# Own rows of the second attention layer come from a slot-ordered copy, and both kinds of scores leave PSUM apart

## The diff under test

`index_phase` also stores `joins` (1 where the next slot has the same destination) and keeps `is_last` (1 in the last slot of a destination). The first attention layer multiplies the norm's scale by `is_last` and also stores its rows in slot order to `own_rows`, one plain DMA per group. The second loads its own rows from there with one plain DMA per group in place of four indirect gathers. Such rows are zero unless they are the last of their destination, so the own scores are spread to the other slots by a reversed scan over `joins`; the score at the end of each group is computed once, ahead of the loop. ScalarE copies own and other scores out of PSUM apart, and VectorE scans and adds them. The gathered rows have four slots in place of eight, the results `y` eight in place of four, and the division writes into `y`, without `r`.

```diff
@@ -414,6 +414,8 @@
...
+            dve.tensor_copy(joins[0:half, :, :], nextT[0:half, :, :]).then_inc(joined, 1)
+            dve.wait_ge(joined, 1)
@@ -421,6 +423,7 @@
...
+                dve.tensor_scalar(side["is_last"][:, h * half:(h + 1) * half], turn2[:, h, 0:half], FAR, None, ALU.is_lt)
@@ -2090,7 +2095,13 @@
...
                              .to_broadcast([H, ROWS + 1])).then_inc(keyed[t.slot(2)], 16)
-            weave(sp, [stage(0, load)])
+
+            def store_own(t):
+                sp.wait_ge(s("y_done"), t.g + 1)
+                sp.dma_start(edge_rows(c.own_dram, t.g), y[:, t.slot(4), :, :]).then_inc(kept[t.slot(4)], 16)
+            weave(sp, [stage(0, load), stage(10, store_own)])
+            for v in range(4):
+                sp.wait_ge(kept[v], len(range(v, GROUPS, 4)) * 16)
@@ -2303,6 +2315,7 @@
...
                     dve.wait_ge(s("y_done"), t.g - 1)
+                chained("only_last", dve.tensor_tensor(rs[:, u, :], rs[:, u, :], side["is_last"][:, bass.ds(t.g * K4, K4)], ALU.mult), t.g)
                 row_shift(dve, off[:, u, :], mv[:, u], rs[:, u, :], s, "b", t.g)
@@ -2675,16 +2688,19 @@
...
-        xs, xd = sb("xs", [P, 8, K4, D]), sb("xd", [P, 8, K4, D])
-        at, at_last = sb("at", [P, 4, 2, K4], I32), sb("at_last", [P, 4, K4], I32)
-        keys, cuts = sb("keys", [P, 2, ROWS]), sb("cuts", [H, 2, ROWS + 1])
+        xs, xd = sb("xs", [P, 4, K4, D]), sb("xd", [P, 8, K4, D])
+        at, at_last = sb("at", [P, 4, K4], I32), sb("at_last", [P, 4, K4], I32)
+        keys, cuts, joins = sb("keys", [P, 2, ROWS]), sb("cuts", [H, 2, ROWS + 1]), sb("joins", [H, 2, ROWS])
+        end_key, end_at, end_row = sb("end_key", [GROUPS, 2]), sb("end_at", [GROUPS, 1], I32), sb("end_row", [GROUPS, D])
+        end_T, end_score, own_score = sb("end_T", [P, 2, GROUPS]), sb("end_score", [H, GROUPS]), sb("own_score", [H, ROWS])
+        own_raw = sb("own_raw", [H, 2, ROWS])
...
-        den, r, y = sb("den", [P, K4, H]), sb("r", [P, 2, K4, D]), sb("y", [P, 4, K4, D])
+        den, y = sb("den", [P, K4, H]), sb("y", [P, 8, K4, D])
@@ -2705,29 +2721,31 @@
...
             def gather(t):
-                u, v = t.slot(4), t.slot(8)
+                u = t.slot(4)
                 pool.wait_ge(s("at"), t.g + 1)
-                if not t.early(8):
-                    pool.wait_ge(s("msg"), t.g - 7)
+                if not t.early(4):
+                    pool.wait_ge(s("msg"), t.g - 3)
                     pool.sem_inc(s("issuing"), 1)
-                    pool.wait_ge(s("summed"), t.g - 7)
+                    pool.wait_ge(s("xT0"), t.g - 3)
                 pool.sem_inc(s("issuing"), 1)
-                for to, kind, got in ((xs[:, v], OTHER, got_s[v]), (xd[:, v], OWN, got_d[v])):
-                    for k in range(K4):
-                        pool.indirect_dma_start(to[:, k, :], None, c.x3_dram[:, :],
-                                                bass.IndirectOffsetOnAxis(ap=at[:, u, kind, k:k + 1], axis=0)).then_inc(got, 16)
+                for k in range(K4):
+                    pool.indirect_dma_start(xs[:, u, k, :], None, c.x3_dram[:, :],
+                                            bass.IndirectOffsetOnAxis(ap=at[:, u, k:k + 1], axis=0)).then_inc(got_s[u], 16)
             def scatter(t):
-                v = t.slot(4)
+                v = t.slot(8)
                 pool.wait_ge(s("at_last"), t.g + 1)
...
                 for k in range(K4):
-                    pool.indirect_dma_start(c.out[:, :], bass.IndirectOffsetOnAxis(ap=at_last[:, v, k:k + 1], axis=0),
+                    pool.indirect_dma_start(c.out[:, :], bass.IndirectOffsetOnAxis(ap=at_last[:, t.slot(4), k:k + 1], axis=0),
                                             y[:, v, k, :], None, bounds_check=N - 1, oob_is_err=False).then_inc(sent[v], 16)
+            pool.wait_ge(s("end_at"), 1)
+            pool.indirect_dma_start(end_row[:, :], None, c.x3_dram[:, :], bass.IndirectOffsetOnAxis(ap=end_at[:, 0:1], axis=0))\
+                .then_inc(s("end_row"), 16)
             weave(pool, [stage(0, gather), stage(9, scatter)])
-            for v in range(4):
-                pool.wait_ge(sent[v], len(range(v, GROUPS, 4)) * 16 * K4)
+            for v in range(8):
+                pool.wait_ge(sent[v], len(range(v, GROUPS, 8)) * 16 * K4)
@@ -2737,14 +2755,23 @@
...
                              .to_broadcast([H, ROWS + 1])).then_inc(keyed[t.slot(2)], 16)
-            weave(sp, [stage(0, load)])
+                sp.dma_start(joins[0:H, t.slot(2), :], side["joins"][bass.ds(t.g * ROWS, ROWS)].rearrange("(o n) -> o n", o=1)
+                             .to_broadcast([H, ROWS])).then_inc(keyed[t.slot(2)], 16)
+
+            def load_own(t):
+                if not t.early(8):
+                    sp.wait_ge(s("summed"), t.g - 7)
+                sp.dma_start(xd[:, t.slot(8), :, :], edge_rows(c.own_dram, t.g)).then_inc(got_d[t.slot(8)], 16)
+            sp.dma_start(end_key[:, :], side["keys"][1:EP + 1].rearrange("(g r) -> g r", r=ROWS)[:, ROWS - 2:ROWS]).then_inc(s("end_key"), 16)
+            weave(sp, [stage(0, load_own), stage(0, load)])
...
                 x, got = ((xs, got_s), (xd, got_d))[n]
-                v = t.slot(8)
-                pe.wait_ge(got[v], (t.turn(8) + 1) * 16 * K4)
+                slots = (4, 8)[n]
+                v = t.slot(slots)
+                pe.wait_ge(got[v], (t.turn(slots) + 1) * 16 * (K4, 1)[n])
                 pe.wait_ge(s(f"xT_sb{n}"), t.g)
@@ -2789,16 +2828,15 @@
...
                 if not t.early(4):
-                    b = t.back(4)
-                    act.wait_ge(got_s[b.slot(8)], (b.turn(8) + 1) * 16 * K4)
-                    act.wait_ge(got_d[b.slot(8)], (b.turn(8) + 1) * 16 * K4)
-                act.activation(at[:, t.slot(4), :, :], side["index"][:, bass.ds(t.g, 1), 0:2, :].rearrange("p o n k -> p (o n) k"),
+                    act.wait_ge(got_s[t.slot(4)], t.turn(4) * 16 * K4)
+                act.activation(at[:, t.slot(4), :], side["index"][:, bass.ds(t.g, 1), OTHER, :].rearrange("p o k -> p (o k)"),
                                ACT.Copy).then_inc(s("at"), 1)
...
                 if not t.early(4):
-                    act.wait_ge(sent[u], t.turn(4) * 16 * K4)
+                    b = t.back(4)
+                    act.wait_ge(sent[b.slot(8)], (b.turn(8) + 1) * 16 * K4)
                 act.activation(at_last[:, u, :], side["index"][:, bass.ds(t.g, 1), LAST, :].rearrange("p o k -> p (o k)"), ACT.Copy)\
@@ -2831,8 +2877,9 @@
...
-                v, u = t.slot(4), t.slot(2)
+                v, u = t.slot(8), t.slot(2)
...
+            ends()
@@ -2876,7 +2934,7 @@
...
-                dve.wait_ge(keyed[u], 32 * (t.turn(2) + 1))
+                dve.wait_ge(keyed[u], 48 * (t.turn(2) + 1))
@@ -2918,6 +2977,9 @@
...
+            dve.wait_ge(s("end_key"), 16)
+            dve.tensor_scalar(end_at[:, :], end_key[:, 1:2], float(N - 1), None, ALU.min).then_inc(s("end_at"), 1)
+            dve.wait_ge(s("end_score"), 1)
```

More of the change, by code:

```diff
@@ L387, in index_phase @@
         keyed, turned, keyedT, stored = c.sem(name + "keyed"), c.sem(name + "turned"), c.sem(name + "keyedT"), c.sem(name + "stored")
-        cuts = c.sb(name + "cuts", [P, 2, P], ctx=ctx)
+        cuts, joins, joined = c.sb(name + "cuts", [P, 2, P], ctx=ctx), c.sb(name + "joins", [P, 2, P], ctx=ctx), c.sem(name + "joined")
         loaded, marked, back = c.sem(name + "loaded"), c.sem(name + "marked"), c.sem(name + "ix_back")
@@ L446, in _ @@
             sp.dma_start(side["cuts"][0:1].rearrange("(o n) -> o n", o=1), sentinels[0:1, 0:1]).then_inc(stored, 16)
-            sp.wait_ge(stored, 80)
+            sp.wait_ge(joined, 1)
+            sp.dma_start(side["joins"][:].rearrange("(h t p) -> t h p", h=2, p=P), joins[0:half, :, :]).then_inc(stored, 16)
+            sp.wait_ge(stored, 96)
 def boundary_phase(c, name, side):
@@ L2049, in attention_two @@
         got_s, sent = ([s(f"{n}{u}") for u in range(4)] for n in ("got_s", "sent"))
-        got_d = [s(f"got_d{u}") for u in range(8)]
+        got_d, kept = [s(f"got_d{u}") for u in range(8)], [s(f"kept{u}") for u in range(4)]
         split = lambda v: v.rearrange("p k (h d) -> p k h d", h=H)
@@ L2291, in finish @@
                     dve.wait_ge(sent[v], t.turn(4) * 16 * K4)
+                    dve.wait_ge(kept[v], t.turn(4) * 16)
                 dve.wait_ge(s("rn"), t.g + 1)
@@ L2696, in attention_three @@
         keyed = [s(f"keyed{u}") for u in range(2)]
-        sent = [s(f"sent{u}") for u in range(4)]
-        got_s, got_d = ([s(f"{n}{u}") for u in range(8)] for n in ("got_s", "got_d"))
+        sent, got_s = ([s(f"{n}{u}") for u in range(m)] for n, m in (("sent", 8), ("got_s", 4)))
+        got_d = [s(f"got_d{u}") for u in range(8)]
         split = lambda v: v.rearrange("p k (d h) -> p k d h", h=H)
@@ L2757, in scores @@
                 pe.wait_ge(s("e_raw"), t.g)
-                for i, (n, f) in enumerate((n, f) for n in range(2) for f in range(2)):
```

(58 more changed lines are left out.)

## The program it belongs to

```python
s_u = x @ W_u.T + b_u
s_v = x @ W_v.T
e = s_u[src] + s_v[dst]
e = jnp.where(e >= 0, e, 0.2 * e)
m = jax.ops.segment_max(e, dst, num_segments=n_nodes)
e_exp = jnp.exp(e - m[dst])
denom = jax.ops.segment_sum(e_exp, dst, num_segments=n_nodes)
probs = e_exp / denom[dst]
xh = x.reshape(n_nodes, head_dim, num_heads)
msg = xh[src] * probs[:, None, :]
out = jax.ops.segment_sum(msg, dst, num_segments=n_nodes)
...
x = _layernorm(x + _L3_gnn_ref(x, L3_gnn_W_u, L3_gnn_b_u, L3_gnn_W_v, src, dst), axis=-1)
```

## The kernel as it stood

| what | value |
|---|---|
| median of 3 runs | 6241.22 us (6239.69 to 6245.32) |
| the profiled execution's own time | 6257.55 us |
| its span in the profile | 6255.8 us |
| TensorE matmul busy | 4133.4 us, 66% |
| VectorE busy | 4512.4 us, 72% |
| ScalarE busy | 2886.4 us, 46% |
| GpSimd busy | 4319.2 us, 69% |
| mean granted TensorE clock | 0.772 of full speed |

### Its profile

How to read it: one execution, slowest core, us unless ns; L and a number is a source line. 1 busy time by engine, 2 the same in 40 slices (tenths; PEclk the granted TensorE clock), 3 DMA queues, 4 the chain that set the end, 5 groups by cost and what they waited for, 6 DMA issues and landing times. The chain is left out here.

```text
span 6255.8 us, 85634 instructions
## 1 busy us (share of the span) xinstructions
PE 4133.4 (66%) x17854; PEld 2728.7 (44%) x17854; DVE 4512.4 (72%) x15647; ACT 2886.4 (46%) x7039; POOL 4319.2 (69%) x3928
## 2 busy tenths in 40 slices
PE   5569776435888866575322258788487777587876
PEld 3347454224666644364211135555254444243443
DVE  8868776875766767697433358888688888587776
ACT  1246365432333326465222258888444444344443
POOL 3767364665777767576888857666777777577775
PEclk8789997557999988798655579989755555688786
DMA  2543346985444438565666658888644444233332
GB/s 72 148 84 67 62 134 142 315 308 122 136 137 133 135 86 242 168 173 150 163 147 139 140 188 338 327 311 327 251 135 140 135 134 126 74 110 106 109 108 64
DMA packets 762286, 998.88 MB, mean 160 GB/s; under 512 B 353701, under 2 KB 561775, under 8 KB 749436
## 3 DMA queue, kind: packets, MB, share of 16 engines
q1 hardware_dynamic: 581916, 647.65, 32.6%
q0 software_dynamic: 180064, 348.06, 20.3%
HBM read 571.34 MB, written 480.27 MB: 168 GB/s over the span
## 5 line engine op out<-in xcount | busy, mean ns | idle before, releaser
L1601 PE MATMUL l_acc<-l_x,l_same 128*128 128x256 f32 x1200 | 411.2, 503 | 583.3 <-DMA l_x<-h_rows,l_at 487.0
L1601 PEld LDWEIGHTS l_acc<-l_x,l_same 128*128 128x128 f32 x1200 | 290.5, 254 | 679.5 <-issue 266.3
L1526 POOL DMA_INDIRECT l_x<-h_rows,l_at x400 | 443.5, 1109 | 131.6 <-issue 118.3
L760 PE MATMUL so_rank<-so_hot,ltri 128*128 128x256 bf16 x800 | 269.2, 336 | 336.7 <-DVE so_hot L658 331.1
L2015 PE MATMUL n_prod<-wg,n_xT 128*128 128x264 f32 x1568 | 489.1, 438 | 0.0
L1912 POOL TENSOR_SCALAR n_h<-n_rec 128x1024 f32<-128x1024 f32 x98 | 271.2, 2768 | 269.9 <-ACT n_rec L1954 269.8
L1536 POOL DMA_INDIRECT a_rows<-l_h,l_at_last x200 | 321.5, 1608 | 60.9 <-issue 59.7
L1689 DVE SCALAR_TENSOR_TENSOR l_square<-l_total 128x256 f32<-128x256 f32 x600 | 219.6, 421 | 191.4 <-ACT l_total L1647 191.4
L1647 ACT ACTIVATE l_total<-l_acc 128x1024 f32<-128x1024 f32 x150 | 153.1, 1021 | 437.9 <-PE l_acc L1601 437.2
L788 POOL DMA_INDIRECT s_sorted<-so_rows,so_at x200 | 204.6, 1023 | 192.3 <-DVE so_at L719 130.8
L2015 PEld LDWEIGHTS n_prod<-wg,n_xT 128*128 128x128 f32 x1568 | 284.4, 202 | 84.2 <-issue 8.5
(11 more groups left out here) (449 smaller groups left out, 14374.4 us busy)
## 6 DMA issues: line engine op xcount, KB each, us to landing
x_rows<-n_rec SPq DMA_DIRECT2D x98, 1056.0 KB
h_rows<-l_h SPq DMA_DIRECT2D x100, 512.0 KB
l_old<-h_rows SPq DMA_DIRECT2D x100, 512.0 KB
n_x<-x_in SPq DMA_DIRECT2D x98, 512.0 KB, 5.4
a_rows<-n_y SPq DMA_DIRECT2D x98, 512.0 KB, 5.1
n_x<-a_rows SPq DMA_DIRECT2D x98, 512.0 KB
x_rows<-n_x SPq DMA_DIRECT2D x98, 512.0 KB
out<-n_y SPq DMA_DIRECT2D x98, 512.0 KB
```

Source lines behind the costliest of these rows:

```text
L760: pe.matmul(out, c.ltri[:, :], sh.hot2[:, t.slot(2) * K4 + k, :], start=True, stop=False)
L1526: pool.indirect_dma_start(x[:, u, k, :], None, table[:, :], bass.IndirectOffsetOnAxis(ap=at[:, u, k:k + 1], axis=0), bounds_check=rows - 1 ...
L1601: last = pe.matmul(acc[:, t.slot(accs), k, :], same[:, t.slot(4), k, :], x[:, t.slot(4), k, :], start=True, stop=True)
```

## On the chip

Change in run time: +0.66%.

The changed kernel took 6283.93 us (median of 4 runs, 6279.13 to 6287.55) against 6241.9 us before on the same chip: a ratio of 1.0066, 95% interval 1.0049 to 1.0084. It is 42 us slower. The forecast was 6203 us, in the range 6168 to 6240.

The account below looks back on a forecast made before the run. GpSimd's indirect DMAs were taken to bound the second attention layer at 16.0 us a group. 6241 us, less 60 saved there, plus 22 paid back, gave 6203 us, range 6168 to 6240.

Parts of the forecast that it names:

- GpSimd was the limit: Second attention layer: GpSimd, never waiting, takes 16.0 us a group; four gathers removed take away 5.1 us, leaving 10.9 us.
- VectorE's work is 13.9 us a group, now the longest: Second layer: VectorE's 12.0 us a group plus 1.9 us for an added scan and addition, 13.9 us, becomes longest.
- Some 0.9 us of waits, so 14.8 us a group: Second layer: VectorE waits of 0.9 us a group make 14.8 us in place of 16.0, 60 us saved.
- The first layer pays 15 us, the index phases 3: First attention layer: 8 us for last-row flag multiplication, 7 us for waits and added stores; index phases perhaps 3 us more.
- The group ends cost 4 us net: Ahead of the second layer's first gather: serial chain computing group-end scores, 4 us net, since the pipeline then fills faster.
- a ring through the four slots: Second layer: gathers wait for messages four groups back; at 15.9 us a group, 5 us saved, 6258 us; chance of slower 0.10.

## Review

### Why the prediction was wrong

The change takes four of GpSimd's twelve indirect DMAs a group out of the second attention layer and adds 2.0 us of work a group to VectorE. The forecast was 6203 us, 38 us faster; it took 6283.9 us, 42 us slower (ratio 1.0066).

**The main cause** is a ring through the fixed lists of TensorE and VectorE, which the forecast did not have. TensorE hands the softmax weights back behind an accumulation that waits for VectorE's carry (the running sum that one group passes to the next), and behind the turning of gathered rows; VectorE makes the next carry only behind the messages, which need the weights. Moving that one stage ahead of the accumulation, with all work, slots and DMAs as in the change, took the kernel to 0.9981 of before, 53 us below the change, and the group from 16.47 to 15.36 us. Without the added VectorE work (own part left out of the scores) the same move was worth 120 us (1.0038 to 0.9845). The ring is longer than VectorE's own list only in the groups in which TensorE had a lower clock, as shown further down; TensorE's clock alone, with the order as it was, was not put back by any run.

**GpSimd was the limit: right for 400 us of trace, and not enough.** It had no wait over 0.3 us before, and with eight issues it had room (busy 77% before, 52% after). But with the four issues taken away the ring was the next limit, not far below the 16.0 us a group. With eight slots and without the added work neither engine gives a reason for the pace: VectorE's list takes 13.0 us, GpSimd's eight issues 11.6 us, and a group still took 15.42 us.

**"VectorE's work is 13.9 us a group, now the longest": right in kind, too small.** I took the busy share of one stretch (75% of 16.0 us). The list without waits took 15.02 us in the changed kernel, 14.3 us busy and 0.7 us of short gaps, and 13.0 us without the added work. Before, the average was 15.63 us a group, not 16.0: the first nine intervals took 11.9 to 15.2 us, and TensorE waited for no gathered row there. So even a perfect overlap had 0.6 us a group to win, 30 us, and not 60.

**"Some 0.9 us of waits, so 14.8 us a group": this is the step that failed.** The measured group is 16.47 us, 1.67 us more than forecast. VectorE was busy 14.3 us of it, 0.4 more than forecast, and idle 2.2 us in place of 0.9: 0.7 us in the short gaps and 1.45 us waiting. The ring is 1.1 us of that (16.47 less 15.36). The four slots for gathered rows lengthen the ring: the gather now waits for the messages, GpSimd up to 11 us, and TensorE then waited 1.0 us a group for the rows; with eight slots that wait was gone and the kernel took 1.0017 of before, 31 us less, where moving the stage was worth 53 us. Of what is left above VectorE's list, about 0.3 us a group are its stalls at the end of its loop over eight groups, 4.6 to 5.0 us each and three in the layer, as here, in the changed kernel (start, duration, idle before):

```profile
5762.10 0.16 DVE L615 SCALAR_TENSOR_TENSOR l_off<-l_mv,l_rs 128x4 f32<-128x4 f32 x1
5766.83 0.42 DVE L2905 TENSOR_TENSOR l_carry<-l_total,l_fade 32x256 f32<-32x256 f32 x1 [4.57 <-issue]
```

Before, the same three places showed 0.5 us each. The Trainium skill says, in "Runtime: NRT & Kernel Launch", section "Instruction fetch mechanics", that a taken branch to code outside the small window of fetched instructions stalls the engine until it is loaded. The place of the stalls, once per eight groups at the list's start, agrees; no run here changed the loop, so that cause is argued and not shown, and why the stall was short before stays open.

**"The first layer pays 15 us, the index phases 3": not there.** With only those parts of the change the kernel took 0.9989 of before (0.9979 to 0.9999). Neither the 0.16 us multiplication nor the 512 KB store of each group can be seen in the time, although VectorE was busy 90% there.

**"The group ends cost 4 us net": better than thought.** The chain ahead of the first gather took 8.2 us more, and the first carry came 14.7 us earlier after that gather, because only sources are gathered.

The way to a slower kernel that the prediction named was a ring through the four slots: a gather waits for the messages of four groups back, and TensorE turns its rows ahead of the weights. It had one chance in ten and 15.9 us a group. It was half right: TensorE's order of turning and weights is in the true ring, and the slots were worth 31 us; but the true ring closes through VectorE's carry and not through the gather, and with eight slots a group still took 15.89 us. "Perfetto Trace Analysis" in the Trainium skill, section "Identifying the Most-Contended Engine", advises to take the engine with the highest occupancy as the one to improve first. In the changed kernel that is VectorE at 84 to 87%; here the measurement differs, since taking 2.0 us a group from it brought 17 us of 98 as long as the ring stood, and 85 us once it was cut.

TensorE's clock has a part in this. In the kernel with eight slots and without the added work TensorE waits for no rows, and its groups separate by the clock. These are two stretches between carry and messages, in two groups that follow one another (stretch and length in us, busy us and instructions of TensorE, its weight load, VectorE, ScalarE and GpSimd, then granted clock, DMA share, GB/s):

```profile
5889.84:5898.10 8.26, 7.52 (x27) 5.47 (x27) 4.46 (x7) 5.21 (x11) 5.09 (x5) 0.53 0.40 141
5906.47:5912.02 5.55, 5.55 (x33) 3.22 (x30) 4.46 (x7) 5.20 (x11) 2.25 (x2) 0.92 0.38 137
```

VectorE did the same work in both. At 0.53 it then waited 3.66 us for the weights, at 0.92 0.95 us. So it goes from 5480 to 6150 us: 23 such stretches with a clock of 0.51 to 0.58 took 7.4 to 8.3 us, 20 with 0.89 to 1.00 took 5.3 to 5.7 us, and the groups mostly 16.6 and 14.0 us. The order of the list and the lower clock hold the pace together: where the clock was near the upper level, the ring cost VectorE about 1 us, where it was near the lower one up to 3.7 us. In the changed kernel itself, up to 6190 us, it is the same: 12 stretches with a clock of 0.81 to 1.00 took 6.65 to 7.0 us, which is VectorE's own work, and 31 with 0.50 to 0.75 took 7.4 to 9.3 us. In the kernel before, in an early stretch with the clock at 1.00, messages followed the carry after 4.85 us and a group took 13.25 us, with the same order of TensorE's list:

```profile
5450.00:5550.00 100.00, 85.85 (x392) 43.07 (x389) 85.79 (x178) 47.90 (x103) 75.89 (x74) 1.00 0.37 115
```

```profile
5510.27 0.42 DVE L2858 TENSOR_TENSOR l_carry<-l_total,l_fade 32x256 f32<-32x256 f32 x1
5515.12 0.19 DVE L2893 COPY l_msg<-l_ps_back 128x32 f32<-128x32 f32 x1 [0.25 <-DVE l_prob L2875]
5523.52 0.42 DVE L2858 TENSOR_TENSOR l_carry<-l_total,l_fade 32x256 f32<-32x256 f32 x1
```

There the ring is hidden behind VectorE's own work. What stays open is why the clock fell, from 0.85 over 5500 to 6150 us before to 0.73 after. One reason may be that the change took work from TensorE: its eight score matmuls took 3.60 us before and 1.89 us after, both at a full clock. Two kernels meant to give that work back did not (1.90 us, as in the change), so this was not tested. Filler matmuls raised the clock to 0.79 and left the pace at 16.47 us. What was shown is that the new order cuts the ring at an unchanged clock (0.73); what the changed kernel would take at the upper level throughout was not measured.

### What to carry to other kernels

Before work is moved off the engine that never waits, follow one instruction that comes once per iteration through the other engines' fixed lists to its next occurrence: the longest such ring can be the next limit, and no engine's busy share shows it. Price TensorE's part of it at the clock that the rows show, at both levels: 8.3 and 5.6 us here. Put the stage that another engine waits for ahead of stages that themselves wait for that engine; here that one line was worth 53 us, and four more buffer slots 31. Price an engine by the length of its list between two occurrences without waits (15.0 us), not by its busy share of a stretch (13.9 us).

### What the runs showed of the hardware

- VectorE stood 4.6 to 5.0 us at the end of each pass of a loop of eight groups in the changed kernel, 4.1 to 4.8 us with eight slots and no added work, 0.5 us in the kernel before and 3.0 to 3.2 us with the same second layer behind the changed first one. A wait of 3.66 us for the weights in the same group did not take the stall away (4.08 us). What sets its length is not shown.
- Making own and other scores as two sums in different rows of PSUM (0 to 7 and 32 to 39), in place of one sum in rows 0 to 7, nearly halved the time of the same eight matmuls. Before, at a granted clock of 1.00:

```profile
5468.23 3.60 PE L2759 MATMUL l_ps_score<-l_xT,wuv 128*8 128x512 f32 x8
```

  after, also at 1.00:

```profile
5810.37 1.89 PE L2787 MATMUL l_ps_score<-l_xT,wuv 128*8 128x512 f32 x8
```

  It did not matter whether the matmuls of the two ranges took turns or all of one came first (1.90 us). "TensorEngine Tiling (Array Packing)" in the Trainium skill, section "Key Properties", says that tiles of the array operate independently and can load weights and multiply in parallel; the two times agree. In the changed kernel TensorE waits for the carry right behind these matmuls (2.4 us a group), so the gain had no visible part in the pace; no run had it alone.
- A plain 512 KB store per group beside 12 indirect DMAs raised the DMA share of the first layer from 0.45 to 0.55 and cost no time that could be measured.
